# h1 staged in natural layout and transposed by DMA, y multiplied one step later, a fourth score bank

## The diff under test

The split into halves of h1 now happens before the transpose: ScalarE writes relu(h1) as float16 into a staging slot of the running row, VectorE writes the remainder beside it, and one DMA transpose moves both halves into `h1T`. It takes a turn among the row's probabilities behind chunk 5, so a row has nine turns at the slots. TensorE's `transpose_h1` is gone, and `make_y(i - 3)` runs after chunk 1 of step i. The PSUM bank that held the transposed h1 becomes the fourth bank for scores.

```diff
...
@@ -98,15 +98,27 @@
     return sum(moved_slot(k) == moved_slot(m) for k in range(m))
 
 
+
+H1_AFTER = 5
+
+
 @functools.lru_cache(None)
 def stages():
 
-    last, found = {}, []
-    for n in range(TILES * CHUNKS):
-        slots = SLOTS[n // CHUNKS // SUPER]
-        slot = min(slots, key=lambda k: (last.get(k, -1), slots.index(k)))
-        found.append((slot, last.get(slot)))
-        last[slot] = n
+    turns = []
+    for i in range(TILES):
+        for c in range(CHUNKS):
+            turns.append((i, c))
+            if c == H1_AFTER and i >= 2:
+                turns.append((i - 2, "h1"))
+    turns += [(TILES - 2, "h1"), (TILES - 1, "h1")]
+    used, holds, found = {}, {}, {}
+    for n, turn in enumerate(turns):
+        row = turn[0] if turn[1] != "h1" else min(turn[0] + 2, TILES - 1)
+        slots = SLOTS[row // SUPER]
+        slot = min(slots, key=lambda k: (used.get(k, -1), slots.index(k)))
+        found[turn] = (slot, holds.get(slot))
+        used[slot], holds[slot] = n, turn
     return found
 
 
@@ -234,10 +246,9 @@
         hT_ps = [banks[:, b, :] for b in (0, 1)]
         g_ps = [banks[:, b, :] for b in (2, 3)]
         s_ps = [banks[:, b, :] for b in (4, 5)]
-        score_ps = [banks[:, b, :] for b in range(SCORE_BANKS)]
+        score_ps = [banks[:, b, :] for b in (0, 1, 2, 6)]
         scoresT_ps = banks[:, 3, :]
         att_ps = [banks[:, b, :] for b in (4, 5)]
-        h1T_ps = banks[:, 6, :]
         y_ps = banks[:, 7, :]
 
         ident_made = sem("ident_made")
...
@@ -372,7 +383,13 @@
                 sp.wait_ge(pT_lo_made, n + 1)
                 wait_from(sp, att_done, n - CHUNKS + 1)
                 sp.dma_start_transpose(pT[:, c].rearrange("p h b n -> p (h b) n"),
-                                       stage[stages()[n][0]].rearrange("p h n -> p (h n)")).then_inc(pT_in[c], 16)
+                                       stage[stages()[i, c][0]].rearrange("p h n -> p (h n)")).then_inc(pT_in[c], 16)
+
+            def transpose_h1(i):
+                sp.wait_ge(h1_lo_made, i + 1)
+                wait_from(sp, y_done, i)
+                sp.dma_start_transpose(h1T[:, :, :, :].rearrange("p h k n -> p (h k) n"),
+                                       stage[stages()[i, "h1"][0]].rearrange("p h n -> p (h n)")).then_inc(h1T_in, 16)
 
             def store_x1(i):
                 sp.wait_ge(x1_made, i + 1)
@@ -402,6 +419,8 @@
                     store_scoresT(i, c)
                 for c in range(CHUNKS):
                     transpose_probs(i, c)
+                    if c == H1_AFTER and i >= 2:
+                        transpose_h1(i - 2)
                     if i + 1 < TILES and c in (3, 5, 7):
                         store_adj(i + 1, (c - 3) // 2)
                     if i + 1 < TILES and c < (i + 1) // SUPER:
@@ -432,10 +451,12 @@
             sp.wait_ge(probs_made, TILES * CHUNKS)
             load_adjT(0, 0, 0, adjT_in_first[0])
             load_adjT(0, 1, 0, adjT_in_first[1])
+            transpose_h1(TILES - 2)
             next_x(TILES - 1)
             load_adjT(0, 2, 0, adjT_in_first[2])
             sp.wait_ge(att_done, TILES * CHUNKS - CHUNKS // 2)
             load_adjT(0, 3, 0, adjT_in_first[3])
+            transpose_h1(TILES - 1)
             store_x1(TILES - 1)
             sp.wait_ge(att_done, TILES * CHUNKS)
             for t in range(GT):
@@ -582,26 +603,35 @@
                 nc.scalar.activation(scoresT_sb[:, moved_slot(m)].rearrange("p b n -> p (b n)"), scoresT_ps,
                                      ACT.Copy).then_inc(scoresT_made, 1)
 
+            def stage_free(i, c):
+
+                slot, before = stages()[i, c]
+                row = i if c != "h1" else i + 2
+                if before is None:
+
+                    R = row // SUPER
+                    if slot in (RAW, RAW + 1):
+                        act.wait_ge(scoresT_done, max(m + 1 for m in range(moved(row, R + 1)) if raw_slot(m) == slot - RAW))
+                    if slot in (MOVED, MOVED + 1):
+                        act.wait_ge(scoresT_out[slot - MOVED],
+                                    16 * sum(moved_slot(m) == slot - MOVED for m in range(moved(row, R + 1))))
+                elif before[1] == "h1":
+                    act.wait_ge(h1T_in, (before[0] + 1) * 16)
+                else:
+                    act.wait_ge(pT_in[before[1]], (before[0] + 1) * 16)
+                return slot
+
             def p_hi_of(i, c):
                 n = i * CHUNKS + c
                 act.wait_ge(probs_made, n + 1)
-                slot, before = stages()[n]
-                if before is not None:
-                    act.wait_ge(pT_in[before % CHUNKS], (before // CHUNKS + 1) * 16)
-                else:
-
-                    R = i // SUPER
-                    if slot in (RAW, RAW + 1):
-                        act.wait_ge(scoresT_done, max(m + 1 for m in range(moved(i, R + 1)) if raw_slot(m) == slot - RAW))
-                    if slot in (MOVED, MOVED + 1):
-                        act.wait_ge(scoresT_out[slot - MOVED],
-                                    16 * sum(moved_slot(m) == slot - MOVED for m in range(moved(i, R + 1))))
+                slot = stage_free(i, c)
                 nc.scalar.activation(stage[slot][:, 0], probs[:, c * CW:(c + 1) * CW], ACT.Copy,
                                      scale=P_SCALE).then_inc(pT_hi_made, 1)
 
-            def h1T_hi_of(i):
-                act.wait_ge(h1T_done, i + 1)
-                nc.scalar.activation(h1T[:, 0].rearrange("p k n -> p (k n)"), h1T_ps, ACT.Relu).then_inc(h1T_hi_made, 1)
+            def h1_hi_of(i):
+                act.wait_ge(h1_made, i + 1)
+                slot = stage_free(i, "h1")
+                nc.scalar.activation(stage[slot][:, 0], h1_sb[:, :], ACT.Relu).then_inc(h1_hi_made, 1)
 
             def y_hi_of(i):
                 act.wait_ge(y_done, i + 1)
@@ -627,8 +657,6 @@
                 p_hi_of(i, 0)
                 exp_part(i, 3)
                 p_hi_of(i, 1)
-                if i >= 3:
-                    y_hi_of(i - 3)
                 if i + 1 < TILES:
                     cast_adj(i + 1, 0)
                 p_hi_of(i, 2)
@@ -636,9 +664,11 @@
                 if i + 1 < TILES:
                     cast_adj(i + 1, 1)
                 p_hi_of(i, 4)
+                if i >= 3:
+                    y_hi_of(i - 3)
+                p_hi_of(i, 5)
                 if i >= 2:
-                    h1T_hi_of(i - 2)
-                p_hi_of(i, 5)
+                    h1_hi_of(i - 2)
                 p_hi_of(i, 6)
                 if i + 1 < TILES:
                     cast_adj(i + 1, 2)
@@ -653,9 +683,9 @@
             for i in range(TILES):
                 step(i)
             y_hi_of(TILES - 3)
-            h1T_hi_of(TILES - 2)
+            h1_hi_of(TILES - 2)
             y_hi_of(TILES - 2)
-            h1T_hi_of(TILES - 1)
+            h1_hi_of(TILES - 1)
             y_hi_of(TILES - 1)
 
             def group(G, slot):
...
@@ -868,15 +898,15 @@
             def normalise1(i):
                 dve.wait_ge(rough_made, i + 1 + GROUPS)
                 newton_step(STATS0 + i * TILE_STATS + 2, 1)
-                wait_from(dve, h1T_done, i)
+                wait_from(dve, h1_lo_made, i)
                 nc.vector.tensor_scalar(h1_sb[:, :], x_sb[:, :], moments[:, 0, 0:1], rstd[:, 0:1],
                                         ALU.subtract, ALU.mult).then_inc(h1_made, 1)
 
-            def h1T_lo_of(i):
-                dve.wait_ge(h1T_hi_made, i + 1)
-                nc.vector.scalar_tensor_tensor(out=h1T[:, 1].rearrange("p k n -> p (k n)"), in0=h1T_ps, scalar=0.0,
-                                               in1=h1T[:, 0].rearrange("p k n -> p (k n)"),
-                                               op0=ALU.max, op1=ALU.subtract).then_inc(h1T_lo_made, 1)
+            def h1_lo_of(i):
+                dve.wait_ge(h1_hi_made, i + 1)
+                to = stage[stages()[i, "h1"][0]]
+                nc.vector.scalar_tensor_tensor(out=to[:, 1], in0=h1_sb[:, :], scalar=0.0, in1=to[:, 0],
+                                               op0=ALU.max, op1=ALU.subtract).then_inc(h1_lo_made, 1)
 
             def y_lo_of(i):
                 dve.wait_ge(y_hi_made, i + 1)
...
@@ -950,6 +978,8 @@
                     if c == 5:
                         make_row_fac(i)
                     p_lo_of(i, c)
+                    if c == H1_AFTER and i >= 2:
+                        h1_lo_of(i - 2)
 
             make_penalty(0, 0)
             make_penalty(0, 1)
@@ -961,13 +991,13 @@
             gather_stats1(TILES - 2)
             gather_variance1(TILES - 2)
             normalise1(TILES - 2)
-            h1T_lo_of(TILES - 2)
+            h1_lo_of(TILES - 2)
             make_x1(TILES - 1)
-            y_lo_of(TILES - 2)
             gather_stats1(TILES - 1)
             gather_variance1(TILES - 1)
             normalise1(TILES - 1)
-            h1T_lo_of(TILES - 1)
+            h1_lo_of(TILES - 1)
+            y_lo_of(TILES - 2)
```

(34 more changed lines are left out.)

## The computation

```python
def _L0_gnn_ref(x, adj, weight, bias, node_w, edge_w):
    node_att = softmax(x @ node_w, axis=0)
    h = x @ edge_w
    e = where(adj > 0, h @ h.T, -9e15)
    combined_att = node_att * softmax(e, axis=1)
    return adj * combined_att @ (x @ weight) + bias

def _L1_gnn_ref(features, adj, weight):
    return relu((adj @ features) @ weight)

def reference(x, adj, ...):            # x is 4096 x 512, adj 4096 x 4096, float32
    h = maximum(_layernorm(x), 0.0)
    x = x + _L0_gnn_ref(h, adj, L0_gnn_weight, ...)
    h = maximum(_layernorm(x), 0.0)    # h1 below
    return x + _L1_gnn_ref(h, adj, L1_gnn_weight)
```

## The kernel as it stood

| what | value |
|---|---|
| median of 3 runs | 1867.82 us (1866.21 to 1869.01) |
| profiled execution | 1872.58 us, span 1870.7 us, mean granted TensorE clock 0.994 |
| TensorE busy | 1817.0 us, 97% |
| VectorE busy | 980.3 us, 52% |
| ScalarE busy | 657.8 us, 35% |
| DMA queue q1 | 531792 packets, 322.51 MB, 67.4% of 16 engines' span |

### Its profile

How to read it: one execution, slowest core, us unless ns; L and a number is a source line. 1 busy time by engine, 2 the same in 40 slices (tenths; PEclk the granted TensorE clock), 3 DMA queues, 4 the chain that set the end, 5 groups by cost and what they waited for, 6 DMA issues and landing times.

```text
span 1870.7 us, 23669 instructions
## 1 busy us (share of the span) xinstructions
PE 1817.0 (97%) x8710; PEld 867.2 (46%) x8710; DVE 980.3 (52%) x2067; ACT 657.8 (35%) x1062; POOL 67.8 (4%) x80
## 2 busy tenths in 40 slices
PE   6999969999999999999999999999999999999999
PEld 3444434444444444444444444444444444444444
DVE  7765445565656556676677887767761311200000
ACT  3332444444444444544454554544530000000000
POOL 0000000000000000000000000000000000000000
PEclk9999989999999999999999999999999999999999
DMA  5101266666677777888889999999989966744400
GB/s 184 47 28 50 85 156 163 163 172 172 180 182 187 177 200 180 186 204 207 219 200 231 234 228 256 252 243 251 264 181 238 266 188 182 196 113 110 109 17 22
DMA packets 531893, 323.81 MB, mean 173 GB/s; under 512 B 411216, under 2 KB 468560, under 8 KB 521552
## 3 DMA queue, kind: packets, MB, share of 16 engines
q1 hardware_dynamic: 531792, 322.51, 67.4%
HBM read 142.08 MB, written 79.69 MB: 119 GB/s over the span
## 4 chain that ended last, share of the span: by engine, by line
PE 80%; DVE 6%; DMA 6%; ACT 4%; issue 3%; SPq 1%; POOL 0%; DVEq 0%; ACTq 0%; POOLq 0%
PE banks L1018 28%; PE banks L1096 24%; PE banks L1138 24%; PE banks L1024 4%; DMA arena<-shared 2%; ACT probs L569 2%; DMA adj_scratch<-shared 2%; DMA x_sb<-in_x 1%; DVE shared L695 1%; DVE probs L838 1%; ACT shared L599 1%; DVE probs L846 1%; SPq L374 1%; ACT shared L563 1%; DVE shared L820 1%
## 5 line engine op out<-in xcount | busy, mean ns | idle before, releaser
L1096 PE MATMUL banks<-s_hi,arena 128*128 128x512 f16 x2048 | 629.9, 380 | 0.0
L1096 PE MATMUL banks<-s_lo,arena 128*128 128x512 f16 x1024 | 388.9, 380 | 0.0
L1096 PEld LDWEIGHTS banks<-s_hi,arena 128*128 128x128 f16 x2048 | 200.7, 98 | 233.0 <-issue 1.6
L599 ACT ACTIVATE shared<-probs 128x512 f16<-128x512 f32 x237 | 147.4, 626 | 255.3 <-DMA arena<-shared 230.4
L695 DVE SCALAR_TENSOR_TENSOR shared<-probs,shared 128x512 f16<-128x512 f32 x237 | 164.1, 695 | 124.1 <-ACT shared L599 124.1
L1018 PE MATMUL banks<-gT_hi 128*128 128x512 f16 x576 | 219.3, 381 | 1.4 <-DVE s_lo L695 1.4
L1018 PE MATMUL banks<-gT_lo,gT_hi 128*128 128x512 f16 x576 | 219.3, 381 | 0.0
L1018 PE MATMUL banks<-gT_hi,gT_lo 128*128 128x512 f16 x576 | 219.1, 380 | 0.0
L985 DVE TENSOR_TENSOR s_lo<-s_lo,probs 128x512 f32<-128x512 f32 x32 | 22.1, 692 | 367.6 <-ACT s_lo L664 367.6
L838 DVE CUSTOM_DVE_ANT_0 probs<-banks,shared 128x512 f32<-128x512 f32 x144 | 98.8, 691 | 204.1 <-PE banks L1018 202.3
L1138 PE MATMUL banks<-gT_hi,arena 128*128 128x512 f16 x512 | 194.0, 379 | 0.0
(11 more groups left out here) (89 smaller groups left out, 1648.1 us busy)
## 6 DMA issues: line engine op xcount, KB each, us to landing
arena<-in_adj SPq DMA_DIRECT2D x64, 1024.0 KB, 6.2
adj_scratch<-shared SPq DMA_DIRECT2D x128, 256.0 KB, 5.6
scores_scratch<-scoresT_sb SPq DMA_DIRECT2D x112, 256.0 KB, 2.3
probs<-scores_scratch SPq DMA_DIRECT2D x112, 256.0 KB, 3.6
s_lo<-in_adj SPq DMA_DIRECT2D x16, 1024.0 KB, 5.7
arena<-in_x SPq DMA_DIRECT2D x8, 1024.0 KB, 5.4
x_sb<-in_x SPq DMA_DIRECT2D x32, 256.0 KB, 3.9
x_scratch<-x_sb SPq DMA_DIRECT2D x32, 256.0 KB, 5.7
```

What stands on the lines that cost most here:

```text
L599: nc.scalar.activation(stage[slot][:, 0], probs[:, c * CW:(c + 1) * CW], ACT.Copy, scale=P_SCALE).then_inc(pT_hi_made, 1)
L1096: last = nc.tensor.matmul(att_ps[i % 2], pT[:, c, h, b, :], s[:, j, :], start=(j == 0 and m == 0), stop=(j == TILES - 1 and m == 2))
```

## A guess before measuring

TensorE was taken to set the pace, losing time only in the last rows. Terms 15 + 9 - 2 = 22 us off 1867.8 gave 1846 us, range 1831 to 1861.

## Measured

Slower: a run takes 1.1% more time than it did.

The changed kernel takes 1890.41 us (median of 4 runs, 1886.64 to 1894.58), the kernel before 1868.41 us in the same comparison: ratio 1.0109, 95% interval 1.0083 to 1.0134. It is 16 to 25 us slower, where 22 us less had been forecast. The profiled execution took 1889.11 us with a span of 1887.3 us.

What follows compares the result with a forecast made beforehand.

Steps and rivals of the forecast that it cites:

- 15 us for the transposes of h1 taken off TensorE: On TensorE: 32 groups of four float32 transposes go, 19.4 us busy; counted 0.5 us for each of 30 groups.
- two waits taken off it: On TensorE: waits of 5.7 us before the transposes of h1 and 3.3 us before the products of y go.
- 2 us given back to a full DMA: Last rows: DMA is full, so part of the waits comes back as later probabilities; 2 us given back.
- TensorE sets the pace: Middle rows: TensorE busy 50.00 of 50.00 us, VectorE 31.20, ScalarE 21.94; only in the last rows TensorE loses time.
- the last chunks' staging about 3 us later, which the next row's scores hide: Early rows: a ninth use of the staging slots per row delays the last chunks about 3 us, hidden by next scores.
- the second term: In the sum 15 + 9 - 2, the 9 us: TensorE's waits before h1's transposes and y's products vanish.
- the fourth score bank frees little: Score banks in PSUM: a fourth bank frees little, since no wait for a score bank is seen; no size given.
- The scenario of the other side: Rows 20 to 31: DMA limits, each transpose adds 2 to 3 us, slots delay further; near 1873 us; slower: 0.07.

Runs made afterwards that it cites:

- the same small edit: Changed kernel, shared staging slots kept, with x added to itself where the bias was added: 1888.28 us, ratio 1.0100.

## Afterwards

### Why the prediction was wrong

The forecast was 22 us less: 15 us for the transposes of h1 taken off TensorE, 9 us for two waits taken off it, 2 us given back to a full DMA. Measured were 22 us more. The main cause is the ninth turn at the staging slots: with h1 staged in a buffer of its own and all the rest of the change kept, the kernel took 1864.79 us, 23.5 us less than the changed kernel with the same small edit (1888.28 us), and 5.9 us less than the kernel before. Some 7 of these 23.5 us came by way of an overlap of GpSimd and VectorE that the later order brought about: with GpSimd's addition cut to one column the two kernels are 16.7 us apart (1883.76 and 1867.08 us). The second cause is the added DMA transposes in the last rows: put alone into the kernel before, they cost 16.3 us (1887.03 against 1870.73 us). The two together turn the sum round: -22 + 16 + 23.5 is 17.5 us slower, inside the measured 16 to 25 us. It is a rough sum, since the forecast's 22 us and the 16 us share the last rows; but the kernel with h1's own buffer, which has only the second cause, misses the forecast gain by the same 16 us.

- That TensorE sets the pace and gains the transposes back: right in kind. In steps 6 to 9 a step is 0.44 us shorter, 13 us over 30 rows, against 15 us counted.
- That the ninth turn makes "the last chunks' staging about 3 us later, which the next row's scores hide": this step failed. The delay was about right in the early rows (in rows 3 to 10 the last high half was staged from 0.5 us ahead of the next step's start to 0.6 us behind it, and now 2.1 to 3.4 us behind it). But in rows 16 to 19 only four chunks of scores stand ahead of the products, while there are still two slots (from row 20 on there are three and more). There the last high half came 3.7 to 7.8 us behind, and the masks, the raw copy (ScalarE's copy of the masked scores) and the transposes of the next row's scores came late: TensorE waited 0.72, 4.41, 1.39, 2.92 and 3.78 us in steps 16 to 20, 13.2 us in all, where it had waited for none of this before. I had followed the slots and not the order of ScalarE and VectorE behind them. The waits of ScalarE for a landing, from the trace of the changed kernel, show what the extra turn is:

```profile
ACT shared L628 <- DMA arena<-shared: 230.8, 102, 6.5
ACT shared L634 <- DMA arena<-shared: 49.1, 23, 7.0
...
ACT shared L628 <- DMA h1T<-shared: 9.3, 10, 2.5
```

  Before, the first of these was 230.4 us and the others did not exist. With h1's own buffer it is 235.6 us and the others are gone, although h1's high half keeps its place in ScalarE's order: it is the slot and not the operation. How much comes from h1 waiting for a slot and how much from the later chunks waiting for h1 was not separated by a run; by the trace it is 49 to 9 us.
- That waits of 9 us vanish and 2 us come back for the full DMA: the second term was mis-sized by far. With h1's own buffer, y waits 7.2 us for the DMA that brings h1 instead of 9.0 us for h1 and its halves, and the score transposes wait 6.4 us more (26.6 against 20.2 us), so nothing of the 9 us was left. The added transposes alone made steps 24 to 30 12.6 us longer. The forecast took a DMA share of 1.02 for a full DMA and priced the transfers by that. But with the transposes added alone the share rose from 0.99 to 1.07 between 1250 and 1300 us, and their issues on SyncE make 13.6 us of the chain that ended last in those steps, a term that the forecast did not have. Whether the DMA engines or the issuing set the limit stays open.
- That the fourth score bank frees little: not contradicted; with h1's own buffer and three banks instead of four, step 5 keeps its 44.06 us.
- The scenario of the other side (a full DMA that lengthens each row from row 20 on by 2 to 3 us, and the slots) came nearest to what happened, but at 1873 us it was priced 17 us too low. It put the slots' damage behind the DMA's, where the runs show it in steps 16 to 20 with a DMA share of 0.80 to 0.82; and the transposes added alone cost nothing up to step 23 and 1.8 us a step from 24 to 30.
- Not foreseen: TensorE's clock fell after some of the stalls. The stretch 900 to 950 us of the changed kernel has a granted clock of 0.93, against 1.00 before; and behind the stalls of steps 17, 19 and 20 together 25 matmuls started 0.43 us apart instead of 0.216, which is some 5 us lost on top of the idle time.

### What to carry to other kernels

Before a ring of staging buffers gets one more user, ask what the wait for a slot holds up: on engines that work in order, it is everything listed behind it, here the masks of the next row. Check the row with the least work to hide it, not the typical one. And look at each stretch, at the DMA share and at the time that the issuing engine needs, before moving work from an engine to the DMA: the same transpose cost nothing at a share of 0.85, and 12.6 us over seven steps where the share was about 1 and its issue, 1.3 to 3.1 us, lay on the chain that ended last.

### What the hardware showed that I had not expected

VectorE was busy 20 us more in the changed kernel with as many operations. Nearly all of it comes from 20 rows in which GpSimd's addition of the bias overlaps a VectorE operation that reads two SBUF operands. Timeline of both engines in the changed kernel:

```profile
960.75 0.69 DVE L908 SCALAR_TENSOR_TENSOR shared<-h_sb,shared 128x512 f16<-128x512 f32 x1 [1.53 <-ACT shared L634]
960.92 1.66 POOL L529 TENSOR_TENSOR x_sb<-x_sb,bias_sb 128x512 f32<-128x512 f32 x1 [16.02 <-DMA x_sb<-in_x]
961.36 1.76 DVE L876 TENSOR_TENSOR probs<-probs,arena 128x512 f32<-128x512 f32 x1
```

The product with the adjacency row takes 1.76 us instead of its median of 0.685 us. Before, three such operations overlapped, with h1's own buffer two; with the addition cut to one column no such operation is above 0.9 us, and VectorE's busy time with shared slots is 981.1 us again. The Trainium skill, page "SBUF — State Buffer", section "SBUF: two separate sides", says that VectorE and GpSimd share a pair of SBUF ports under an exclusive lock, and that the one that comes second is blocked until the first is done. The trace agrees: when the product begins, 1.22 us of the addition are left, and 1.22 + 0.685 is 1.9 us, near the 1.76 measured; the addition itself began under h1's low half and took 1.66 us instead of its median of 1.27 before. So here a delay on ScalarE brought two other engines into each other's way.

The other is the clock. After idling 4.41 us, TensorE's next matmuls start 0.43 us apart (1.2 GHz) until 936.4 us, some 5.6 us. The Trainium skill, page "TensorE: Matmul & The Clock Gate", section "What's actually happening", calls the throttled state the default one, which activity releases; the rows fit that. With the 4.41 us of idle time and the slow matmuls behind it step 17 took 42.44 us, 7.5 us more than the 34.98 us of an undisturbed step with the same work (steps 16 and 19 of the kernel with h1's own buffer).
